# First batch's preparation placed among the last attention steps of the front, with the front's buffers laid over late-used ones

### Which function is being tuned?

```python
def reference(x, txt, ...):
    h = _L0_tok_ref(x, L0_tok_W, L0_tok_b)                      # (16, 196, 64)
    h = jnp.concatenate([h, txt], axis=1)                       # (16, 708, 64)
    h = h + _L0_attn_ref(_layernorm(h), ...)                    # q, k, v; kv = k2^T v; v + q2 kv / sqrt(N)
    h = h + _L0_ffn_ref(_layernorm(h), ...)
    return h

def _L0_ffn_ref(x, ...):
    sx = jnp.einsum('bsh,ndh->bnsd', x, hl_w) + hl_b[None, :, None, :]
    q = jnp.einsum('bnsd,neod->bneso', sx, wq)
    k = jnp.einsum('bnsd,nod->bnso', sx, wk)
    v = jnp.einsum('bnsd,nod->bnso', sx, wv)
    scores = jnp.einsum('bnesd,bntd->bnest', q, k) * d ** 0.5 + causal
    att = jax.nn.softmax(scores, axis=-1)
    ...
```

### Which lines change?

The `A` work of iteration -2 is cut into nine ranges of slots, and every compute engine runs a range inside each of the steps 3 to 8, once in the middle of the step (half 0) or at its end (half 1). For that the buffers that are used only from the scores on come first in the layout, so that the front's buffers lie over them alone; `X` shrinks from eight pairs to two, and its loads from the third pair on wait for a free half, behind all text loads. The clears that stood in iteration -2 now stand at the start of GpSimd's and VectorE's programs, and five clears of late buffers in iteration -1.

```diff
-        X = sb("X", [P, PAIRS, PAIR, KCHUNKS, PATCHES], stack=first)
+        X = sb("X", [P, 2, PAIR, KCHUNKS, PATCHES], stack=first)
...
+        PT = [sb(f"PT{j}", [P, EXPERTS, SEQ - j * P]) for j in range(TILES)]
+        OT = sb("OT", [P, PADDED])
+        RAW = sb("RAW", [P, HEADS, TILES, SELC])
...
+        S4 = sb("S4", [P, 6, HEADS * TILES, EXPERTS])
...
+        EARLY = {(3, 1): (0, 5), (4, 1): (5, 9), (5, 1): (9, 14), (6, 0): (14, 19), (6, 1): (19, 21),
+                 (7, 0): (21, 27), (7, 1): (27, 42), (8, 0): (42, 65), (8, 1): (65, SLOTS)}
+
+        def early(eng, iteration, step, half):
+
+            if (step, half) in EARLY:
+                schedule(eng, iteration, (-2,), range(*EARLY[step, half]))
...
+            def patches(i):
+                if i >= 2:
+                    sp.wait_ge(S("tok_psum"), i - 1)
+                sp.dma_start(X[:, i % 2, :, :, :], a["x"][i, :, :, :, :]).then_inc(S(f"x_in{i}"), 16)
...
+            for i in range(2):
+                patches(i)
+                txt(i)
+            for i in range(2, PAIRS):
+                txt(i)
+            for i in range(2, PAIRS):
+                patches(i)
...
-            schedule(sp, iteration)
+            schedule(sp, iteration, range(-2, BATCH + 1))
...
                       (MT[0][:, :, :], 1), (MT[1][:, :, :], 1), (QA[1][KDIM:P, :, :], 0.0), (OT[:, :], 1.0), (FXT[E:P, :], 0.0),
...
-                        if slot == 9 and it_static(it) == -2:
-                            pool.wait_ge(S("a_rstd"), 1)
-                            clear(4, CLEARS - 1)
                         if slot == 9 and it_static(it) == -1:
                             pool.wait_ge(S("a_rstd"), 2)
-                            clear(CLEARS - 1, CLEARS)
+                            clear(CLEARS - 5, CLEARS)
...
+            clear(0, CLEARS - 5)
+
+            for step in range(STEPS_FROM, PAIRS + 1):
...
+                early(pool, iteration, step, 0)
                 if 0 <= back:
                     pool.wait_ge(S("t2"), 2 * (back + 1))
                     pool.wait_ge(S("h_vo"), back + 1)
                     pool.tensor_tensor(pair(back), pair(back), TMP[:, :, :, :], ALU.add).then_inc(S("h2_done"), 1)
+                early(pool, iteration, step, 1)
...
                         act.activation(KVW[eb, eb], KV1[eb, :], ACT.Copy, scale=SN[eb, 3:4]).then_inc(S("kvw"), 1)
+                early(act, iteration, step, 0)
                 if MID:
                     act.wait_ge(S("q_psum"), mid + 1)
...
+                early(act, iteration, step, 1)
...
+            for dst, value in ((QA[0][KDIM:P, :, :], 0.0), (KA[0][KDIM:P, :, :], 1.0), (KA[1][KDIM:P, :, :], 1.0)):
+                dve.memset(dst, value).then_inc(S("wide_cleared"), 1)
...
+                early(dve, iteration, step, 0)
                 if MID:
                     k2t = two_banks(0).rearrange("p (t b e) -> p t b e", t=TILES, b=PAIR)
...
+                early(dve, iteration, step, 1)
...
                     mm.then_inc(S("q_psum"), 1)
+                early(pe, iteration, step, 0)
                 if tk < PAIRS:
                     tokens(tk)
...
+                attention_step(step)
+                early(pe, iteration, step, 1)
```

More of the change, by code:

```diff
@@ L305, in it_static, with schedule @@
             return it if isinstance(it, int) else None
-        def schedule(eng, iteration):
+        def schedule(eng, iteration, its=range(-1, BATCH + 1), slots=None):
             def run(it, p):
@@ L319, in run @@
                           prev_a=not known or 0 <= t + 1 < BATCH,
-                          first=known and t < 1)
-            for it in range(-2, BATCH + 1):
+                          first=known and t < 1, **({} if slots is None else {"slots": slots}))
+            for it in its:
                 run(it, it % 2)
+        EARLY = {(3, 1): (0, 5), (4, 1): (5, 9), (5, 1): (9, 14), (6, 0): (14, 19), (6, 1): (19, 21),
[3 more added lines that the diff above has]
+                schedule(eng, iteration, (-2,), range(*EARLY[step, half]))
         def apart(eng):
@@ L411, in _, with txt @@
             sp.dma_start(W1S[:, :], a["w1"]).then_inc(S("w1_in"), 16)
[L412 to L413 removed]
+            def patches(i):
+                if i >= 2:
+                    sp.wait_ge(S("tok_psum"), i - 1)
+                sp.dma_start(X[:, i % 2, :, :, :], a["x"][i, :, :, :, :]).then_inc(S(f"x_in{i}"), 16)
+            def txt(i):
                 b = slice(i * PAIR, (i + 1) * PAIR)
@@ L466, in _ @@
         def _(pool):
[L468 to L493, removed]
             clears = [(XFT[0][E:P, :], 0.0), (XFT[0][E:E + 1, :], 1.0), (XFT[1][E:P, :], 0.0), (XFT[1][E:E + 1, :], 1.0), (NM[:, :, :], 0.0),
-                      (MT[0][:, :, :], 1), (MT[1][:, :, :], 1), (OT[:, :], 1.0), (FXT[E:P, :], 0.0), (FXT[E:E + 1, :], 1.0),
-                      (HXT[E:P, :], 0.0), (HXT[E:E + 1, :], 1.0), (QA[1][KDIM:P, :, :], 0.0)]
+                      (MT[0][:, :, :], 1), (MT[1][:, :, :], 1), (QA[1][KDIM:P, :, :], 0.0), (OT[:, :], 1.0), (FXT[E:P, :], 0.0),
+                      (FXT[E:E + 1, :], 1.0), (HXT[E:P, :], 0.0), (HXT[E:E + 1, :], 1.0)]
             assert len(clears) == CLEARS
@@ L503, in clear, with iteration @@
                     pool.wait_ge(S("cleared"), n + 1)
-            clear(0, 4)
-            def iteration(it, p, C, M, A, D1, prev_a, first):
+            def iteration(it, p, C, M, A, D1, prev_a, first, slots=range(SLOTS)):
                 def mask(b, n, j):
@@ L516, in mask @@
                                        ).then_inc(S("masked"), 1)
-                for slot in range(SLOTS):
+                for slot in slots:
                     if A:
@@ L665, in _, with iteration @@
-            act.wait_ge(S("h2_done"), PAIRS)
-            def iteration(it, p, C, M, A, D1, prev_a, first):
+            def iteration(it, p, C, M, A, D1, prev_a, first, slots=range(SLOTS)):
                 def exponentials(slot):
@@ L770, in iteration @@
                             act.activation(FE, FL, ACT.Exp).then_inc(S("fg_exp"), 1)
+            act.dma_start(IDENT, a["ident"]).then_inc(S("ident_in"), 16)
+            act.dma_start(W2S[:, :], a["w2"]).then_inc(S("w2_in"), 16)
+            act.dma_start(W3S[:, :], a["w3"]).then_inc(S("w3_in"), 16)
+            for step in range(STEPS_FROM, PAIRS + 1):
+                tk, nx, mid, back = step + 2, step + 1, step, step - 1
+                MID, BACK = 0 <= mid < PAIRS, 0 <= back
+                if BACK:
+                    act.wait_ge(S("q4s_psum"), back + 1)
+                    at_least(act, "nq", back)
+                    act.activation(NQ, PS[:, 3, Q4S_AT:Q4S_AT + TB], ACT.Sqrt).then_inc(S("q_len"), 1)
+                if MID:
+                    act.wait_ge(S("xnt_psum"), mid + 1)
+                    at_least(act, "q_psum", mid)
+                    act.copy(XNT[:, :], two_banks(0)).then_inc(S("xnt"), 1)
+                if 0 <= nx < PAIRS:
+                    act.wait_ge(S("centred"), nx + 1)
+                    at_least(act, "var", nx)
+                    act.activation(SQ[:, :, :], XC[:, :, :], ACT.Square).then_inc(S("squared"), 1)
+                if BACK:
+                    act.wait_ge(S("gt_psum"), back + 1)
+                    at_least(act, "kv1", back)
+                    act.copy(KKS[:, :], PS[:, 6, KK_AT + P:KK_AT + P + 1]).then_inc(S("kks"), 1)
+                    at_least(act, "kvw_psum", back)
+                    for b in range(PAIR):
+                        eb = slice(b * E, (b + 1) * E)
+                        act.copy(GTB[eb, eb], PS[eb, 6, GT_AT + b * E:GT_AT + (b + 1) * E]).then_inc(S("gt"), 1)
+                if MID:
+                    act.wait_ge(S("k_psum"), mid + 1)
+                    act.wait_ge(S("w_bias"), 1)
+                    at_least(act, "k2t_psum", mid)
+                    act.activation(K2T[:, :], two_banks(2), ACT.Square, bias=BKQ[:, 0:1]).then_inc(S("k2t"), 1)
+                if 0 <= nx < PAIRS:
+                    act.wait_ge(S("var"), nx + 1)
+                    if nx == 0:
+                        act.wait_ge(S("zeroed"), 13)
+                    act.activation(STD, VAR, ACT.Sqrt, bias=EPS[:, 0:1], scale=1.0 / E).then_inc(S("std"), 1)
+                if BACK:
+                    act.wait_ge(S("k_len2"), back + 1)
+                    at_least(act, "k_scale", back)
+                    act.activation(SN[:, 1:2], SN[:, 0:1], ACT.Sqrt, scale=float(SEQ)).then_inc(S("k_len"), 1)
+                    act.wait_ge(S("kv1"), back + 1)
+                    act.wait_ge(S("k_scale"), back + 1)
+                    at_least(act, "t2_psum", back)
+                    for b in range(PAIR):
+                        eb = slice(b * E, (b + 1) * E)
+                        act.activation(KVW[eb, eb], KV1[eb, :], ACT.Copy, scale=SN[eb, 3:4]).then_inc(S("kvw"), 1)
+                early(act, iteration, step, 0)
+                if MID:
+                    act.wait_ge(S("q_psum"), mid + 1)
```

(150 more changed lines are left out.)

422 lines of the change are left out of this document (142 added, 280 removed).

### What did one profiled run look like?

The page is one execution under the profiler, slowest core; times in us unless marked ns, Lnnn a source line. Parts: engine busy times, 40 slices in busy tenths (PEclk is TensorE's granted clock), DMA queues, the critical chain, the costliest instruction groups (busy, mean ns, idle before and its releaser), DMA issues.

```text
span 1648.1 us, 32960 instructions
## 1 busy us (share of the span) xinstructions
PE 1421.9 (86%) x12410; PEld 818.6 (50%) x12474; DVE 1291.9 (78%) x2624; ACT 936.5 (57%) x2039; POOL 716.9 (43%) x838
## 2 busy tenths in 40 slices
PE   6995689989898989899998989898989898988752
PEld 5883335545454545454554545454545454545321
DVE  4764697888889897979898888888888989787332
ACT  3542136656666666656666656565666666665740
POOL 2336323344545454544545444444454545342432
PEclk8996799999999999999999999999999999999985
DMA  8000552223222222323232323232322222230000
GB/s 323 2 1 11 61 73 35 40 35 44 31 35 32 34 30 34 44 35 44 35 44 35 44 35 44 35 44 35 44 31 35 31 35 30 34 44 3 6 5 5
DMA packets 59638, 65.83 MB, mean 40 GB/s; under 512 B 20312, under 2 KB 58200, under 8 KB 58456
## 3 DMA queue, kind: packets, MB, share of 16 engines
q1 hardware_dynamic: 59048, 62.59, 25.8%
q10 hardware_dynamic: 432, 1.13, 0.2%
HBM read 13.31 MB, written 2.90 MB: 10 GB/s over the span
## 4 chain that ended last, share of the span: by engine, by line
PE 50%; DVE 30%; ACT 7%; POOL 5%; issue 5%; DMA 1%; SPq 0%; POOLq 0%; ACTq 0%
PE PS L1287 12%; DVE NM L911 12%; PE PS L1249 9%; PE PS L1264 8%; PE PS L1299 4%; POOL S L576 4%; ACT PT L677 4%; PE PS L1317 3%; DVE NP L911 2%; DVE OT L940 2%; PE PS L1394 2%; PE PS L1267 2%; DVE Y L1058 2%; PE PS L1399 1%; DVE YC L961 1%
## 5 line engine op out<-in xcount | busy, mean ns | idle before, releaser
L677 ACT ACTIVATE PT<-PS 128x392 f32<-128x392 f32 (+3 forms) x1408 | 690.1, 522 | 283.2 <-PE PS L1249 272.8
L911 DVE TENSOR_REDUCE NM<-PS 128x1 f32<-128x452 f32 (+4 forms) x1216 | 690.2, 587 | 161.6 <-PE PS L1264 105.6
L1264 PE MATMUL PS<-KA,QA 125*128 125x452 bf16 (+5 forms) x2048 | 490.8, 292 | 63.8 <-DVE NM L911 28.3
L1249 PE MATMUL PS<-QA,KA 128*128 128x392 bf16 (+3 forms) x1344 | 460.1, 345 | 65.7 <-ACT PT L677 58.9
L514 POOL TENSOR_SCALAR_AFFINE_SELECT PT<-PT 128x512 f32<-128x512 f32 (+1 forms) x384 | 249.1, 658 | 374.1 <-ACT PT L677 372.7
L1287 PE MATMUL PS<-PT,VA 128*32 128x196 f32 (+4 forms) x5120 | 306.0, 366 | 0.4 <-POOL PT L514 0.4
L1264 PEld LDWEIGHTS PS<-KA,QA 125*128 125x128 bf16 (+1 forms) x2048 | 181.5, 100 | 203.7 <-DVE NM L911 93.3
L1249 PEld LDWEIGHTS PS<-QA,KA 128*128 128x128 bf16 (+1 forms) x1408 | 143.7, 103 | 250.9 <-ACT PT L677 163.2
L1267 PE MATMUL PS<-MASKB,IDB 128*128 128x128 bf16 (+3 forms) x896 | 226.6, 253 | 0.0
L1287 PEld LDWEIGHTS PS<-PT,VA 128*32 128x32 f32 x5120 | 137.6, 109 | 151.6 <-issue 124.7
L576 POOL TENSOR_TENSOR S<-S,NEG_HALF 128x24 f32<-128x24 f32 x32 | 137.0, 4282 | 2.7
(11 more groups left out here) (198 smaller groups left out, 1597.5 us busy)
## 6 DMA issues: line engine op xcount, KB each, us to landing
QA<-Q SPq DMA_DIRECT2D x192, 177.0 KB, 6.4
X<-in_x SPq DMA_DIRECT2D x8, 1176.0 KB, 13.9
KA<-K SPq DMA_DIRECT2D x128, 44.2 KB, 6.8
KA<-K2B SPq DMA_DIRECT2D x64, 44.2 KB, 7.0
MT<-MK SPq DMA_DIRECT2D x64, 44.2 KB, 4.4
out<-OUT SPq DMA_DIRECT2D x16, 160.0 KB
H<-in_txt SPq DMA_DIRECT2D x8, 256.0 KB, 13.3
QA<-NT SPq DMA_DIRECT2D x32, 33.2 KB
```

What stands on the lines that cost most here:

```text
L677: act.activation(PT[j][0:r, e0:e0 + ne, lo - j * P:lo - j * P + w], PS[0:r, ring_bank(S_BANKS, p, slot), 0:ne * w].rearrange("p (e w) -> p ...
L911: dve.tensor_reduce(dst, PS[0:r, ring_bank(M_BANKS, 1 - p, slot), 0:ne * w].rearrange("p (e w) -> p e w", e=ne), AX.X, ALU.max, negate=Tru ...
L1249: pe.matmul(PS[0:r, ring_bank(S_BANKS, p, slot), 0:ne * w], KA[p][:, n, j * P:j * P + r], QA[p][:, h0:h0 + ne, lo:lo + w], start=True, sto ...
L1264: mm = pe.matmul(bank[:, e * w:(e + 1) * w], QA[q][0:P - MROWS, n * EXPERTS + e0 + e, s0:s0 + r], KA[q][0:P - MROWS, n, lo:lo + w], start= ...
```

### How fast was the old version?

| what | value |
|---|---|
| median time | 1650.55 us |
| the profiled execution's time / its span | 1650.08 us / 1648.1 us |
| mean granted TensorE clock | 0.962 |
| PE busy | 1421.9 us (86%) |
| DVE busy | 1291.9 us (78%) |
| ACT busy | 936.5 us (57%) |
| POOL busy | 716.9 us (43%) |

### What was expected?

Bound by latency in a one-batch chain from the front's end to the first maxima. Transfers 19.5 us earlier, clears 1.3 us later: 1650.5 - 19.5 + 1.3, about 1632.5 us, range 1625 to 1640.

### What happened to the run time?

The edit hardly moved the run time (-0.48%).

| | before | after |
|---|---|---|
| median of five runs, us | 1650.55 | 1642.4 |
| lowest to highest, us | 1650.32 to 1652.7 | 1642.13 to 1645.58 |
| after / before | | 0.9952, 95% interval 0.9937 to 0.9966 |
| the profiled execution's time / its span, us | 1650.08 / 1648.1 | 1642.18 / 1640.1 |
| first maxima's matmuls, us from the start | 175.10 | 167.31 |

The kernel became 8.2 us faster; 18 us were forecast, with a range from 1625 to 1640. Nearly all of the gain is there when the first maxima start (175.10 - 167.31 = 7.8 of the 8.0 us between the two spans), and next to nothing is won or lost behind them.

A forecast was written before the change was run, and what follows sets the result against it.

The forecast's parts named there:

- the clears at the start: Start of GpSimd's program: clears in and beside its 16.69 us idle sum to about 17.8 us, first norm some 1.3 us later.
- the 23.2 us of preparation: Batch 0's preparation, from 137.76 to 160.99 between front and first maxima, moves into steps 3 to 8.
- steps 3 to 6 get longer: Front, steps 3 to 6: about 1 us of delay, ScalarE's square and turns standing ahead of the step's own copies.
- step 7 gets longer: Step 7: about 5.5 us of delay; residual, projection, copies and split come ahead of squares and key sums step 8 needs.
- from the start of that copy to the start of the transfers: Step 8: after KVW's copy ends, the fourth projection's copy, rest and split take 3.3 us; 4.0 us from its start.
- from there to the main part's first matmuls: Behind the front: issuing and landing of the transfers before the maxima's matmuls stay at 14.1 us.
- VectorE's own three clears: Start of VectorE's program: its three clears end before they are needed; no delay counted.
- The loads of X through two halves: Front: the loads of X through two halves keep ahead of the tokens; no delay counted.
- The strongest way to end slower: Steps 3 to 8: shared bank and in-order waits lock engines, 4 us each, 24 us, about 1653 us; slower 0.03.

### Why was the prediction wrong?

The change was forecast to gain 18 us (1632.5 us, range 1625 to 1640) and gained 8.2 us (1642.4). The direction and the path were right: batch 0's preparation left the chain between the front and the main part, and the transfers follow the front's last copy of `KVW` (the scaled product of keys and values, which a step's last products need) by 3.9 us, as forecast. Too small was the delay of the front by what was put into it, in three terms of the sum, and by far the most in the clears at the start, where a wait had been overlooked. The main cause: a 9.54 us clear at the start of GpSimd's program held a scaling on VectorE until it ended, so that the front's first norm came 8.93 us late instead of 1.3. With this clear alone put back behind the front the kernel took 1635.9 us, inside the range.

The forecast added how much later the front's last step would come, and set that against the 23.2 us of preparation that left the chain. The traces of before and after give each term (0.3 us more came between the first norm and step 3):

| step of the forecast | forecast, us | measured, us | from |
|---|---|---|---|
| the clears at the start delay the first norm | 1.3 | 8.93 | 20.44 to 29.37 |
| steps 3 to 6 get longer | 1 | 2.2 | copy of KVW in step 7, 122.11 to 133.50, less the delay of that in step 3, 70.55 to 79.75 |
| step 7 gets longer | 5.5 | 6.8 | copy of KVW in step 8, 131.00 to 149.23, less the 11.4 so far |
| from the start of that copy to the start of the transfers (the DMAs of batch 0's parts into `QA` and `KA`) | 4.0 | 3.93 | 149.23 to 153.16 |
| from there to the main part's first matmuls, those of the maxima | 14.1 | 14.15 | 153.16 to 167.31 |

**The clears at the start (the step that failed).** The forecast counted only how long GpSimd itself would be busy: 17.8 us of clears, so GpSimd free at about 21.7 and the first norm 1.3 us later. GpSimd was free at 21.78. But during its longest clear, 9.54 us, VectorE stood on one scaling of 128x2 numbers, 8.73 us instead of 0.17, and everything that leads to the norm came behind it. VectorE's own three clears were forecast to end before they are needed. They end at 12.73, where VectorE's first reduction had begun at 8.09 before; without the long clear that costs the first norm at most 0.67 us, but it moved the scaling from 8.41 to 13.08, into the time of the long clear, which begins at 12.24. The long clear is the main cause of the measured outcome: this term makes up 7.6 of the 10.4 us by which the delays were underestimated. That the clear did it was shown in three ways. With this clear put back behind the front the first norm came at 21.11, so that 8.3 of the 8.9 us are its doing, and the kernel took 1635.9 us. With the clear left and only the scaling computed by ScalarE it took 1635.8 us. With the clear written as half as many elements the scaling ended with it at 17.1, and the kernel took 1637.1 us.

**The loads of X through two halves** were forecast to keep ahead of the tokens. With the long clear moved, the first norm is within 0.67 us of its old place and step 1's copy of KVW 0.4 us ahead of its own (43.49, 43.91 before), and steps 1 to 3 are as long as before; so no wait for them shows there.

**Steps 3 to 6** were longer by 2.2 us and not by 1. One microsecond came as described: the transposes of step 5 start 10.29 us late after 9.20 us in step 4, for ScalarE's square waits for VectorE's centring and stands ahead of the step's own copy. A second one came in step 6, where ScalarE copies the turned norm ahead of the squares that the last product waits for. The forecast lumped both into one figure.

**Step 7** was forecast to grow by 5.5 us, for the residual's matmuls, a projection, copies and a split would come ahead of the squares and key sums that step 8 needs. That was described rightly and 1.3 us too small. Timeline of before, from the copy of KVW in step 7 to the first result of step 8:

```profile
122.11 0.71 ACT L646 ACTIVATE KVW<-KV,SN 64x64 f32<-64x64 f32 x2 [1.80 <-DVE KV L865]
122.85 0.90 ACT L650 ACTIVATE Q2T<-PS,BKQ 128x768 f32<-128x768 f32 x1
...
126.04 1.59 PE L1165 MATMUL PS<-K2N 128*128 128x129 f32 x12
...
129.00 0.16 ACT L622 COPY KKS<-PS 128x1 f32<-128x1 f32 x1 [2.60 <-PE PS L1168]
```

and after:

```profile
133.50 0.72 ACT L770 ACTIVATE KVW<-KV,SN 64x64 f32<-64x64 f32 x2 [1.80 <-DVE KV L1092]
...
134.01 1.41 PE L1268 MATMUL PS<-W3S,XFT 65*128 65x16 f32 x12
135.46 0.24 ACT L670 COPY R<-PS 128x96 f32<-128x96 f32 x1 [1.24 <-PE PS L1268]
135.75 0.86 PE L1280 MATMUL PS<-XFT,WK 128*128 128x354 f32 x2 [0.33 <-ACT R L670]
...
136.65 0.46 ACT L679 COPY QR<-PS 128x354 f32<-128x354 f32 x1 [0.95 <-PE PS L1280]
...
137.53 0.89 ACT L775 ACTIVATE Q2T<-PS,BKQ 128x768 f32<-128x768 f32 x1
...
142.09 1.55 PE L1280 MATMUL PS<-XFT,WQ 128*128 128x354 f32 x2 [0.54 <-ACT QR L679]
...
143.43 2.44 PE L1379 MATMUL PS<-K2N 128*128 128x129 f32 x12
...
147.24 0.16 ACT L746 COPY KKS<-PS 128x1 f32<-128x1 f32 x1 [2.52 <-PE PS L1382]
```

The squares (Q2T) start 4.0 us after the copy of KVW instead of 0.7, behind the residual, its copy, the first projection and two copies of it: 3.3 us. The key product starts another 2.7 us later behind two more projections and the wait between them. And it runs at the lower clock, 2.44 us instead of 1.59; from its start to the copy of its result it is 3.81 instead of 2.96 us. That last 0.85 us had not been thought of: the granted clock was 0.83 in the stretch from 138 to 144, behind waits of TensorE of 1.40 and 0.54 us for ScalarE. That these waits made it fall is not shown, for another execution with the same waits kept the full clock.

**What the interleaving was worth.** With the projections and splits left for after the front, the changed kernel took 1645.0 us, only 2.6 us more. The work inside steps 7 and 8 cost the front 7.4 of the 10.2 us that it saved behind it. That it need not is shown by placing it earlier, ahead of step 8's keys, beside the long clear moved away and the residual's product moved behind the projections: 1628.3 us instead of 1635.1 with the projections at their old places, and 1623.1 us with the norm and the projections earlier still, where the end of the front releases the maxima, by estimate 0.6 us after the transfers would have (their start at 135.85 and 14.15 us).

**The strongest way to end slower** (locked queues in every step from 3 to 8, 4 us each) did not occur: of steps 3 to 6 two were not longer at all and two by 1.1 us each.

Open: what the residual's place in step 7 alone is worth. Moving it gave 1635.1 us beside 1635.9, less than the spread of either (1629.5 to 1637.2 and 1634.2 to 1638.2). Nor was a run made that holds TensorE's clock up in steps 6 to 8, so that what the spells of lower clock cost each kernel stays open too.

### What carries over to other kernels?

Clears moved to "idle" time at the start of an engine are not free if the other engine works meanwhile: here a 9.5 us clear on GpSimd with no one waiting for its result delayed the whole kernel by about 6 us through a 0.17 us instruction of VectorE. When work is moved into a pipeline with fixed queues, look for the instant that releases what follows (here the fourth split) and put the work ahead of it by whole steps; here the work placed in the step that the critical chain runs through cost there 7.4 of the 10.2 us it saved. An instruction of a few elements with a duration of microseconds was a wait here (128x2 numbers, 8.73 us); look at what the other engines end at the same moment.

### What did the runs show of the hardware?

- A GpSimd clear holds a VectorE scaling, or a cast from SBUF to SBUF, until it ends: 8.73 us under a 9.54 us clear, 4.00 us under a 4.82 us one, 2.17 us for a cast that came late into one. Beside the same clear, reductions (0.29 us), differences of two SBUF operands (0.47 us for two) and the centring (0.96 us) were not held.
- The hold is reported as the held instruction's busy time, not as idle time: VectorE's sum rose from 1291.9 to 1301.0 us with the same 2624 instructions.
- The clear of `QA` on GpSimd went by elements and not by bytes: 11328 bf16 per partition took 9.54 us, the same bytes as 5664 words 4.82 us.
- In steps with waits of TensorE of 0.5 to 1.4 us the granted clock fell for a while (0.77 and 0.72 as means of two stretches of 6 us), and a pair of products that takes 2.8 us at full clock took 4.5 and 4.0 us. Such spells came in one execution and not in another of nearly the same program with the same waits, so the waits alone do not explain them.
